# Seven warm-up products instead of eleven, and the first weight block's high part taken by VectorE ahead of its low part

## What was changed

`WARM_UP` falls from 11 to 7. The first block of `Wk` is split on VectorE alone: it waits for the load, copies the high part, signals it on a semaphore of its own, and then subtracts for the low part. In the list of items this block's split moves ahead of the first query, so VectorE does it first, and ScalarE, which skips it, begins with the first query. The waits on ScalarE's count of high parts are lowered by one for the later blocks.

```diff
-WARM_UP = 11
+WARM_UP = 7
...
+WHOLE_SPLIT = ("wk", 0)
...
-    items = [("q", 0, 0), wk[0], ("q", 0, 1), wk[1], g[0][0], wk[2], g[0][1]] + splits(("xt", 0)) + [wk[3], g[0][2]]
+    items = [wk[0], ("q", 0, 0), ("q", 0, 1), wk[1], g[0][0], wk[2], g[0][1]] + splits(("xt", 0)) + [wk[3], g[0][2]]
...
+        def wait_for_hi(eng, n):
+
+            if LOADS[n] == WHOLE_SPLIT:
+                eng.wait_ge(whole_hi_ready, 1)
+            else:
+                done = SPLIT_NO[n] + (SPLIT_NO[n] < SPLIT_NO[LOAD_NO[WHOLE_SPLIT]])
+                eng.wait_ge(split_hi_ready, done)
...
             for x in ITEMS:
-                if x[0] == "split":
+                if x[0] == "split" and LOADS[x[1]] != WHOLE_SPLIT:
                     split_load(x[1])
...
-                pe.wait_ge(split_hi_ready, SPLIT_NO[LOAD_NO["wk", 0]] + 1)
+                wait_for_hi(pe, LOAD_NO["wk", 0])
...
             def split_load(n):
                 hi, lo = load_parts(n)
-                dve.wait_ge(split_hi_ready, SPLIT_NO[n] + 1)
+                if LOADS[n] == WHOLE_SPLIT:
+                    dve.wait_ge(*loaded(n))
+                    nc.vector.tensor_copy(hi, rows_of(n)).then_inc(whole_hi_ready, 1)
+                wait_for_hi(dve, n)
                 nc.vector.tensor_tensor(lo, rows_of(n), hi.bitcast(F32), ALU.subtract
                                         ).then_inc(split_ready["dve"], 1)
```

More of the change, by code:

```diff
@@ L286, in build @@
         split_hi_ready = sem("split_hi_ready")
+        whole_hi_ready = sem("whole_hi_ready")
         split_ready = {"dve": sem("split_ready_dve"), "pool": sem("split_ready_pool")}
@@ L453, in lo_part @@
                     pool.wait_ge(top_ready, 1)
-                pool.wait_ge(split_hi_ready, SPLIT_NO[n] + 1)
+                wait_for_hi(pool, n)
                 nc.gpsimd.tensor_tensor(lo, rows_of(n), hi.bitcast(F32), ALU.subtract
```

## The computation

```python
q, k, v = [(x @ W).reshape(8, 2048, 256) for W in (Wq, Wk, Wv)]
a = jnp.einsum('hnd,hmd->hnm', q, k) * 256 ** -0.5
a = a + adj + adj
mask = adj == 0.0
a = jnp.where(mask, -1000000.0, a)
a = jax.nn.softmax(a, axis=-1)
a = jnp.where(mask, 0.0, a)
out = jnp.einsum('hnm,hmd->hnd', a, v).transpose(1, 0, 2).reshape(2048, 2048)
return layernorm(x + out @ Wout)
```

## Baseline

| what | value |
|---|---|
| time, median of 3 runs | 415.94 us |
| span in the profile, slowest core (core 5) | 393.9 us |
| spans of the 8 cores | 392.4 to 393.9 us |
| mean granted TensorE clock, by core | 0.996 to 0.999 |
| PE busy (matmul) | 386.0 us, 98% |
| DVE busy | 271.1 us, 69% |
| ACT busy | 178.2 us, 45% |
| POOL busy | 196.3 us, 50% |
| chain that ended last | PE 94%, DVE 4%, ACT 1% |

### Its profile

One profiled execution on the slowest core, in us unless ns is written; L12 is line 12 of the kernel. 1 busy time (PEld: TensorE's weight loads), 2 busy tenths in 40 slices (PEclk: granted clock), 3 DMA queues, 4 the chain that ended last, 5 costly groups with the idle time before them and its releaser, 6 DMA issues.

```text
span 393.9 us, 4823 instructions; the slowest of 8 cores (392.4 to 393.9 us)
## 1 busy us (share of the span) xinstructions
PE 386.0 (98%) x1778; PEld 317.9 (81%) x1778; DVE 271.1 (69%) x397; ACT 178.2 (45%) x324; POOL 196.3 (50%) x133
## 2 busy tenths in 40 slices
PE   8999999999999999999999999999999999999993
PEld 6788878888888888888888888888888888878883
DVE  0888798956666587864857467786575659986555
ACT  1832317827162525734435243771615241775532
POOL 0494423693759521882654820678190942034340
PEclk9999999999999999999999999999999999999999
DMA  7833002210200120100000011020000001000000
GB/s 209 296 82 80 2 0 81 55 53 2 51 30 18 37 78 29 28 27 2 0 0 2 0 48 61 27 54 1 1 2 0 0 2 53 2 0 0 2 0 27
DMA packets 7782, 14.19 MB, mean 36 GB/s; under 512 B 848, under 2 KB 1360, under 8 KB 7760
## 3 DMA queue, kind: packets, MB, share of 16 engines
q1 hardware_dynamic: 7760, 13.90, 12.4%
HBM read 13.63 MB, written 0.26 MB: 35 GB/s over the span
## 4 chain that ended last, share of the span: by engine, by line
PE 94%; DVE 4%; ACT 1%; issue 0%; DVEq 0%; ACTq 0%
PE ring L601 23%; PE ring L602 22%; PE ring L603 22%; PE ot_acc L601 7%; PE ot_acc L602 7%; PE ot_acc L603 7%; PE ring L782 1%; PE ring L777 1%; PE ring L609 1%; DVE running_max L866 1%; DVE y L939 1%; DVE scores L859 1%; DVE pt L903 0%; DVE tt L837 0%; DVE scores L898 0%; PE shift_row L777 0%
## 5 line engine op out<-in xcount | busy, mean ns | idle before, releaser
L488 POOL TENSOR_TENSOR pt<-scores,pt 128x512 fp32r<-128x512 f32 x44 | 70.4, 1631 | 55.7 <-ACT pt L561 55.7
L837 DVE SCALAR_TENSOR_TENSOR tt<-ring,tt 128x512 fp32r<-128x512 f32 x72 | 49.5, 689 | 35.0 <-ACT tt L548 34.9
L837 DVE SCALAR_TENSOR_TENSOR gt<-ring,gt 128x512 fp32r<-128x512 f32 x56 | 38.3, 690 | 49.1 <-ACT gt L548 48.9
L548 ACT ACTIVATE gt<-ring 128x512 fp32r<-128x512 f32 x56 | 33.2, 596 | 84.5 <-PE ring L603 82.7
L548 ACT ACTIVATE tt<-ring 128x512 fp32r<-128x512 f32 x72 | 42.9, 599 | 60.3 <-PE ring L603 60.2
L476 POOL TENSOR_TENSOR running_sum<-running_sum,scores 128x1024 f32<-128x1024 f32 x23 | 55.2, 2399 | 11.9 <-DVE pt L903 10.9
L859 DVE TENSOR_TENSOR scores<-ring,bias 128x512 f32<-128x512 f32 x64 | 43.3, 690 | 14.1 <-PE ring L603 12.2
L601 PE MATMUL ot_acc<-tt,wv_split 128*128 128x512 f32 x128 | 50.4, 394 | 0.2 <-DVE tt L837 0.2
L601 PE MATMUL ring<-pt,xr 128*128 128x512 f32 x128 | 49.9, 390 | 0.0
L603 PE MATMUL ot_acc<-tt,wv_split 128*128 128x512 f32 x128 | 49.9, 390 | 0.0
L602 PE MATMUL ring<-pt,xr 128*128 128x512 f32 x128 | 49.8, 389 | 0.0
(11 more groups left out here) (130 smaller groups left out, 624.5 us busy)
## 6 DMA issues: line engine op xcount, KB each, us to landing
raw<-operands SPq DMA_DIRECT2D x28, 256.0 KB, 2.6
scores<-operands SPq DMA_DIRECT2D x12, 256.0 KB, 6.9
bias<-adj SPq DMA_DIRECT2D x8, 256.0 KB, 8.9
scores<-first SPq DMA_DIRECT2D x2, 384.0 KB, 4.6
y<-x_res SPq DMA_DIRECT2D x1, 256.0 KB, 3.0
out<-y SPq DMA_DIRECT2D x2, 128.0 KB, 2.1
```

What stands on the lines that cost most here:

```text
L488: nc.gpsimd.tensor_tensor(pt[:, c, 1, :], scores[:, chunk_slot(s, c), :], pt[:, c, 0, :].bitcast(F32), ALU.subtract).then_inc(pt_ready["po ...
L548: nc.scalar.activation(dst[0], src, ACT.Copy, scale=factor).then_inc(hi_ready, 1)
L837: nc.vector.scalar_tensor_tensor(out=dst[1], in0=src, scalar=factor, in1=dst[0].bitcast(F32), op0=ALU.mult, op1=ALU.subtract).then_inc(ban ...
```

## Measured

The kernel now needs 5.1% less time.

| what | before | changed |
|---|---|---|
| time, first measurement, median of 13 runs each | 415.94 us (415.42 to 416.26) | 414.55 us (394.34 to 451.04) |
| ratio, first measurement, as reported | | 0.9486, interval 0.9472 to 0.9499 |
| span in the profile, slowest core | 393.9 us (core 5) | 392.6 us (core 6) |
| spans of the 8 cores | 392.4 to 393.9 us | 392.0 to 392.6 us |
| second measurement (another chip), full-clock runs | 397.16 us, 29 of 29 | 396.43 us, 10 of 11; ratio 0.9981 (0.9972 to 0.9990) |

The 5% of the first ratio is not what the change does. An execution in which some cores are granted a mean TensorE clock of 0.93 or less takes 414 us or more, and one without such a core, called a full-clock execution here, takes about 20 us less.

A forecast was written before the change was run, and what follows sets the result against it. TensorE, 98% busy, was taken to bound the kernel; 0.93 us from fewer warm-ups and some 0.2 us from ScalarE's order summed to 1.1 us, 414.8 us. It predicted 414.9 us, range 414.5 to 416.6.

The forecast's parts named there:

- The sum is 1.1 us: 414.8 us: Kernel start, slowest core: 0.93 us from fewer warm-ups plus some 0.2 us from ScalarE's order, giving 414.8 us.
- which work goes, and that it counts: Kernel start: TensorE bounds the kernel at 98% busy, so an earlier start of its unbroken stream is what counts.
- 0.93 us from the warm-ups: First query, core 5: with seven warm-ups its six passes end at 8.35 instead of 9.28 us, clock rising at 7.3.
- is not the slowest one: First query: a core whose clock rises early is held by the second load, gains little, but isn't the slowest.
- 0.2 us from ScalarE's order: Between query halves: ScalarE's 0.53 us weight copy goes; second half follows after 0.86 us, two copies took 1.13.
- The strongest way to the other side: Before the query: 0.7 us pause may delay the clock's rise to 6.2 us after the query's start, giving 416.6 us.

## Afterwards

### Why the prediction was right about the start and wrong about the time

The prediction took 415.94 us as the time of the kernel before, worked out from its trace that the slowest core would start its steady work 1.1 us earlier, and forecast 414.9 us. Measured first was 414.55 us as a median, but 0.9486 as the ratio, which is 394.6 us. Point by point:

**The main cause of the measured ratio is the granted TensorE clock, not the change; the step that failed is the base.** In 4 of the 13 first executions of the changed kernel every core was granted 0.99 or more of the clock, and they took 394.6 us; the ratio sets these against the 415.9 us of a kernel before that had no execution at this level. The prediction wrote "The sum is 1.1 us: 414.8 us", that is, it subtracted a sum from a trace of 393.9 us from a time of 415.94 us, and never asked about the 22 us between them. In all 15 executions of this kernel on a third chip in which every core was granted 0.99 or more of the clock, device time and slowest span differ by about 1.8 us; so the execution that was profiled and the three that were timed did not run at the same clock. In executions whose clocks are known, cores at a mean clock of about 0.925 have spans of 413 us, the others of the chip 391 to 394 us, and the time is 415 us. The runs of the kernel before in the first measurement came without their clocks; that they were of this kind is inferred from their level, 415.4 to 416.3 us. It is not a property of the kernel: on a second chip none of 29 runs of it was of that kind, on a third 11 of 27 were, and when the changed kernel was measured again beside it the ratios were 0.9981 and 0.9981 (396.43 against 397.16 us, 394.64 against 395.45). That 414.55 us lies so near the forecast is luck: it is the median of 9 executions with such cores and 4 without, a mixture that the prediction had not in view. Whether the change has some small influence on how often it happens stays open; 13 of 13 against 9 of 13 runs, then 0 of 29 against 1 of 11, then 11 of 27 against 3 of 13 don't settle it.

**Right: which work goes, and that it counts.** Fewer warm-ups let the query start earlier, and nothing changes behind the start: on every core of both kernels 382.0 to 382.4 us follow the first product of a low part. With seven warm-ups alone, the split left with ScalarE, the kernel took 396.55 us against 397.16, 0.61 of the whole change's 0.73 us.

**Mis-sized: 0.93 us from the warm-ups.** In the pair of profiles it nearly held, since the first copy of the query comes 0.82 us earlier. But it was the gain of the core whose clock rose last, at 7.1 us by the trace's record and 7.3 by the passes, in an execution with four cores whose clock rose near 7 us. In a second profile of the same kernel the clock had risen by 6.2 us on every core, and the slowest core's span was 393.0 instead of 393.9 us. Measured alone, seven warm-ups brought 0.61 us. Over the 15 executions of the kernel before on the third chip with every core above 0.99 of the clock the slowest span is 393.67 us on average, over 10 such of the changed kernel 392.91: 0.76 us for the whole change, and 0.70 us on the second chip, where 1.1 was forecast. The profiled spans, 393.9 and 392.6 us, lie 0.2 us above the first average and 0.3 below the second, so that they came out 1.3 us apart; that the sum of 393.9 less 1.1 meets the changed kernel's 392.6 within 0.2 us is partly luck. The Trainium skill, in "TensorE: Matmul & The Clock Gate", section "What's actually happening", says that the watch on the engine's activity is free-running and doesn't reset when a kernel starts, so that the rise falls differently from run to run. By that, one profile is one draw, and the traces agree. The same section has the rise vary by 500 ns either way; in one execution of the kernel before it fell between 4.0 and 7.1 us on the eight cores, and there the measurement decides.

**Wrong: that a core held by the second load "is not the slowest one".** On the cores whose clock rises early the query now waits for the second load of 384 KB, which landed between 6.6 and 7.2 us on them; three of eight chains begin with it in one profile of the changed kernel and five in another, where the slowest core is one of them (landing at 7.17 us, the last four passes behind it, 2.00 us together). In the first of these profiles the slowest core was still one whose clock rose late. On the cores it holds the load is a floor under the gain, which fewer warm-ups can't lower.

**Mis-sized: 0.2 us from ScalarE's order.** The second copy of the query does follow the first after 0.86 instead of 1.01 us, and from the first copy's start to the first product of a low part the slowest core took 2.24 instead of 2.38 us, so the profiles have 0.14 us. VectorE's copy alone, with eleven warm-ups, measured 397.07 against 397.16 us, an interval of 0.9988 to 1.0006: between nothing and 0.5 us.

**The strongest way to the other side was real, at a longer pause.** It said that a pause of 0.7 us before the clock's rise could put the rise off. In three profiles of the changed kernel the longest pause between warm-ups and query was 0.59 us, and the latest rise on record was at 7.3 us, hardly later than the 7.1 of before. With three warm-ups the pause is 2.2 us on the slowest core, the rises come between 6.9 and 10.3 us, and the time is 1.75 us above that of seven warm-ups, 0.22% above the kernel before. By the length of its passes the slowest core spent 6.2 us of its query at the low level, what the rival had. Seven warm-ups stay clear of this; where between three and seven it sets in was not measured, nor whether the pause does it or the smaller number of products ahead of it.

### What to carry to other kernels

Before a profile is used to price a change, set its span beside the timed runs: if the difference is tens of microseconds in one case and two in another, they ran at different clocks, and a ratio across them says nothing of the kernel. Warm-up products should end as the first data land: eleven ended 1.9 us too late here, three 2.2 us too early on the slowest core, and the second mistake was the dearer one (0.93 us above eleven, 1.75 above seven). A gain at a start that waits for a clock and for loads is a gain on the maximum over eight cores and many executions; take it from several profiles, not from the latest core of one.

### What the runs showed of the hardware that was not expected

- The mean granted clock differs between chips in executions that otherwise look alike: 0.988 to 0.996 by core on the second chip, where the stretch from 14 to 28 us had 0.82 (63 matmuls instead of 69), and 0.995 to 0.999 on the other two. On the second chip the traces have 0.81 for 6 to 15 us, beginning between 13 and 18 us, and then 1.00 again. Cores with a mean of about 0.925 came in pairs (0 and 1, 2 and 3, 4 and 5, 6 and 7): one pair with the other pair of its die at 0.998, two pairs, or a whole die. The longest execution, 451.04 us, had cores 4 and 5 at 0.814 and 0.813. The Trainium skill, in "TensorE: Matmul & The Clock Gate", section "Seeing it yourself", has a limiter that takes the whole die to 13/16 of the clock, 0.8125, once a third core of the die runs dense matmuls. The stretches at 0.81 and the mean of 0.813 agree with that level; single pairs at 0.925 with the rest of the die at 0.998, and a return to 1.00 after 6 to 15 us while TensorE stayed busy (29.79 of the next 30 us) don't agree with "the whole die" and with a limit that holds as long as the load lasts, and there the measurement decides.
- In one profile a load of 256 KB issued at 2.1 us landed at 11.57 us on one core, and TensorE waited 1.10 us for what was made of it. It was not the slowest core of that execution.
